# First keys earlier, ten-step lead, bias products in four column groups, and the clip as two GpSimd steps and one bf16 step

## The diff under test

The list of each engine is reordered ahead of the loop: the scale of the key weights comes before the levels of the activations; the context attention's division and the turning come after the first scores, and are done by ScalarE and, at steps 2 to 9 of the loop, TensorE, with the identity added by GpSimd. AHEAD goes from 14 to 10. The value products lie at steps -4 and -2. The bias product of 8 chunk rows by 512 columns becomes four products of 32 rows by 128 columns, one for each quarter of the partitions; its three bf16 parts then lie in the same quarter, and need no copies to other partitions. The negative maxima are transposed into the rows where the queries want them, and added by VectorE, where a DMA put them there before. The clip was one VectorE step in f32 between two steps of GpSimd; now GpSimd subtracts the magic number and takes the maximum with -1 into bf16, and VectorE takes the minimum with 1 in bf16. The stretch of the diff below leaves out declarations, DMA order and waits.

```diff
-AHEAD, LAG = 14, 4
+AHEAD, LAG = 10, 4
...
+        def pe_bias(pe, i, wT, b_row, sbc, bank):
             w = WEIGHTS[i]
...
+            pe.wait_ge(E("bias_wide"), 1)
+            pe.wait_ge(E(f"turned_in_{w}"), 16)
             pe.wait_ge(E("b_in"), 16 * len(BIASED))
...
+            pe.wait_ge(E("spread"), i + 1)
+            for k in range(KD):
+                for j in range(4):
+                    pe.matmul(bank[quarter(j), 0:P], bias_wide[:, k].rearrange("p r c -> p (r c)"), wT[:, k, block_of(j)],
+                              start=k == 0, stop=False)
+            for j in range(4):
+                pe.matmul(bank[quarter(j), 0:P], onesf[32 * i:32 * i + 1, 0:32], b_row[32 * i:32 * i + 1, block_of(j)],
+                          start=False, stop=True)
+            for j in range(4):
+                last = pe.matmul(bank[quarter(j), P:2 * P], sbc[:, i % 2, j, 0:32], identf[:], start=True, stop=True)
+            last.then_inc(E("bias_mm"), 1)
+        def dve_split(dve, i, bank):
+            dve.wait_ge(E("bias_mm"), i + 1)
             if i > 1:
...
+                dve.wait_ge(E("split_low"), i - 1)
+            link(dve, dve.tensor_scalar(b_tmp[:, i % 2, 1, :], bank[:, P:2 * P], x_dec.rtb_row[:], None, ALU.mult))
+            dve.tensor_tensor(b_tmp[:, i % 2, 0, :], bank[:, 0:P], b_tmp[:, i % 2, 1, :], ALU.mult).then_inc(E("split0"), 1)
...
+            act.activation(b_bf[:, i % 2, 0, :], b_tmp[:, i % 2, 0, :], ACT.Copy, scale=split[:, CB:CB + 1]).then_inc(E("split_high"), 1)
...
+            pool.tensor_tensor(b_tmp[:, i % 2, 1, :], b_tmp[:, i % 2, 0, :], b_bf[:, i % 2, 0, :], ALU.subtract).then_inc(E("split_rest"), 1)
...
+            act.activation(b_bf[:, i % 2, 1, :], b_tmp[:, i % 2, 1, :], ACT.Copy, scale=split[:, CB + 1:CB + 2]).then_inc(E("split_middle"), 1)
...
+            pool.tensor_tensor(bias_parts[WEIGHTS[i]][:], b_tmp[:, i % 2, 1, :], b_bf[:, i % 2, 1, :], ALU.subtract).then_inc(E("split_low"), 1)
...
+            pe.wait_ge(E("chunks"), 1)
             for k in range(KD):
                 pe.matmul(bank[:, 0:n], w_int[w][:, k, t * P:(t + 1) * P], n_T[:, k, 0:n], start=k == 0, stop=False)
-            pe.matmul(bank[:, 0:n], bias_parts[w][:, t * P:(t + 1) * P], chunk_of[:, 0:n], start=False, stop=True).then_inc(E("qk_mm"), 1)
+            pe.matmul(bank[:, 0:n], bias_parts[w][quarter(t), :], chunk_of[quarter(t), 0:n], start=False, stop=True).then_inc(E("qk_mm"), 1)
...
-            MISC_AT = {8 * g - 5: ("nm", g) for g in range(NG)}
-            MISC_AT.update({-10: ("q", 1), -7: ("k", 1), 13: ("q", 2), 15: ("k", 2), 29: ("q", 3), 31: ("k", 3)})
-            MISC_AT.update({min(16 * ct + 21, STEPS + LAG + 1): ("ctx", ct) for ct in range(KD)})
-            MISC_AT.update({9: ("total", 0), 33: ("total", 1)})
-            MISC_AT.update({1: ("turned", 0), 5: ("turned", 1), 7: ("turned", 2), 17: ("turned", 3)})
-            READ_BY = {"nm": lambda i: ("nm_T", i + 1), "q": lambda i: ("y", 2 * i + 1), "k": lambda i: ("y", 2 * i + 2),
+            MISC_AT = {8 * g - 2: ("nm", g) for g in range(NG)}
+            MISC_AT.update({-1: ("q", 1), 0: ("k", 1), 15: ("q", 2), 17: ("k", 2), 29: ("q", 3), 31: ("k", 3)})
+            MISC_AT.update({min(16 * ct + 23, STEPS + LAG + 1): ("ctx", ct) for ct in range(KD)})
+            MISC_AT.update({2: ("attn", 0), 4: ("attn", 1), 7: ("attn", 2), 9: ("attn", 3)})
+            MISC_AT.update({11: ("turned", 0), 13: ("turned", 1), 18: ("turned", 2), 20: ("turned", 3)})
+            MISC_AT.update({26: ("rows", 3), 10: ("total", 0), 33: ("total", 1)})
+            READ_BY = {"nm": lambda i: ("nm_added", i + 1), "q": lambda i: ("y", 2 * i + 1), "k": lambda i: ("y", 2 * i + 2),
                        "ctx": lambda i: ("ctx", i + 1), "total": lambda i: ("ws", i + 1),
-                       "turned": lambda i: ("turned", i + 1)}
+                       "turned": lambda i: ("turned", i + 1), "attn": lambda i: ("attn_T", i + 1),
+                       "rows": lambda i: ("row_out", 2)}
...
+            SUM_AT = dict(zip((2, 4, 6, 8, 10, 20, 22, 24, 26, 29, 31), range(5, LOOPED)))
             SUM_AT.update(zip((68, 69), range(LOOPED, LOOPED + 2)))
...
+            ROUND_AT = dict(zip((12, 14, 16, 18, 21, 23, 25, 27, 35, 37, 39, 41, 43, 45, 47, 49), range(LOOPED)))
+            W_V_AT, W_O_AT, O_SCALED_AT, X_AGAIN_AT = -5, 33, 29, 36
...
+                at = ROWS * j + HD * (1 - g % 2)
                 dve.wait_ge(E("s_mm"), m + 1)
...
+                if m == 0:
+                    dve.wait_ge(E("nm_clear"), 1)
+                if tile == 0 and g > 1:
+                    dve.wait_ge(E("nm_mm"), g - 1)
+                dve.tensor_reduce(neg_max[:, g % 2, qt, at:at + 1], s_bank[m % 3], AX.X, ALU.max, negate=True).then_inc(E("max"), 1)
             def pe_nm(pe, g):
                 pe.wait_ge(E("max"), 8 * g + 8)
...
+                for qt in range(QT):
+                    last = pe.transpose(misc[:, qt * P:(qt + 1) * P], neg_max[:, g % 2, qt, :], identf[:])
+                last.then_inc(E("nm_mm"), 1)
+            def dve_nm(dve, g):
+                q = heads_of["q"][g % 4]
                 dve.wait_ge(E("nm_mm"), g + 1)
...
+                dve.tensor_tensor(q[:], q[:], misc[:, 0:TQ], ALU.add).then_inc(E("nm_added"), 1)
             def pe_scores_T(pe, n, a):
                 g, tile = divmod(n, 8)
                 j, part = head_of(tile)
                 if tile == 0 and a == 0:
...
+                    pe.wait_ge(E("nm_added"), g + 1)
...
-            def dve_clip(dve, p):
-
-                dve.wait_ge(E("f_round"), p + 1)
-                dve.tensor_scalar(f_raw[:, p % RING, :], f_raw[:, p % RING, :], MAGIC - 1.0, MAGIC + 1.0,
-                                  ALU.max, ALU.min).then_inc(E("f_clip"), 1)
-
             def pool_int(pool, p):
-                pool.wait_ge(E("f_clip"), p + 1)
+                pool.wait_ge(E("f_round"), p + 1)
                 if p == 4:
                     pool.wait_ge(E("turned_mm"), KD)
-                pool.tensor_scalar(f_int_all[:, p, :], f_raw[:, p % RING, :], 1.0, -MAGIC, ALU.mult, ALU.add).then_inc(E("f_int"), 1)
+                pool.tensor_scalar(f_int_all[:, p, :], f_raw[:, p % RING, :], -MAGIC, -1.0, ALU.add, ALU.max).then_inc(E("f_wide"), 1)
+            def dve_one(dve, p):
+                dve.wait_ge(E("f_wide"), p + 1)
+                dve.tensor_scalar(f_int_all[:, p, :], f_int_all[:, p, :], 1.0, None, ALU.min).then_inc(E("f_int"), 1)
...
+            def act_divide(act, n):
+                act.wait_ge(E("e_rec"), 1)
+                act.activation(e_attn[:, n, :], e_attn[:, n, :], ACT.Copy, scale=e_rec[:, n:n + 1]).then_inc(E("e_divided"), 1)
+            def pool_own(pool, n):
+                own = e_attn[:, n, n * P:(n + 1) * P]
+                pool.wait_ge(E("e_divided"), n + 1)
+                pool.tensor_tensor(own, own, identf[:], ALU.add).then_inc(E("e_own"), 1)
+            def pe_attn(pe, n, bank):
+                pe.wait_ge(E("e_own"), KD)
+                for m in range(KD):
+                    last = pe.transpose(bank[:, m * P:(m + 1) * P], e_attn[:, m, n * P:(n + 1) * P], identf[:])
+                last.then_inc(E("attn_mm"), 1)
+            def act_attn(act, n, bank):
+                act.wait_ge(E("attn_mm"), n + 1)
+                act.copy(attn_T[:, n, :], bank).then_inc(E("attn_T"), 1)
...
                     for i in range(2):
...
+                        pool_split_rest(pool, i)
+                        pool_split_low(pool, i)
                     pool.wait_ge(E("parity_in"), 16)
                     for c in range(2):
                         pool_odd(pool, 0, c)
                     pool_weight_scaled(pool, 2)
+                    pool_split_rest(pool, 2)
+                    pool_split_low(pool, 2)
+                    pool.wait_ge(E("split_low"), 3)
+                    pool.tensor_tensor(v_parts[:], bias_parts["v"].unsqueeze(1).to_broadcast([P, 4, P]),
+                                       split[:, CB + 2:].unsqueeze(2).to_broadcast([P, 4, P]), ALU.mult).then_inc(E("v_parts"), 1)
+                    for n in range(KD):
+                        pool_own(pool, n)
                     pool_mix(pool, 1)
...
                     pool_mix(pool, 2)
                     for n in range(-AHEAD, STEPS + LAG + 9):
                         if n - PARTED["odd"] in MISC_AT and MISC_AT[n - PARTED["odd"]][0] in "qk":
                             pool_odd(pool, MISC_AT[n - PARTED["odd"]][1], "qk".index(MISC_AT[n - PARTED["odd"]][0]))
...
-                        if n == W_O_AT - 7:
+                        if n == O_SCALED_AT:
                             pool_weight_scaled(pool, 3)
-                        if n + 1 in ROUND_AT:
-                            pool_round(pool, ROUND_AT[n + 1])
-                        if n - 1 in ROUND_AT:
-                            pool_int(pool, ROUND_AT[n - 1])
+                        if n in ROUND_AT:
```

(141 more changed lines are left out.)

213 lines of the change are left out of this document (53 added, 160 removed).

## The program it belongs to

```python
result, ch_bias, n = _chunk_decompose(x)          # chunks of 64 tokens; bias = (max + min) / 2 of each
def proj(w_orig, w_dq_t, b):
    y = result @ w_dq_t + ch_bias @ w_orig.T      # the second product is the bias product
    return y[:n] + b
Q, K, V = proj(q...) * 16 ** -0.5, proj(k...), proj(v...)       # 32 heads of 16
probs = softmax(einsum('bqhd,bkhd->bhqk', Q, K))
ctx = einsum('bhqk,bkhd->bqhd', probs, V)
out = proj of _chunk_decompose(ctx) with o_weight
x = layernorm(x + out)
attention = softmax(einsum('bnd,bmd->bnm', query(ctx_1024), key(ctx_1024)))
x = layernorm(x + einsum('bln,bmn->blm', x, attention))
wq = clip(round(w / s), -1, 1)                    # ternary weights, s = mean(abs(w))
x = layernorm(x + ffn(x, wq...))                  # gate, up, down, with fwht before each
```

## Where the time went without the edit

| | |
|---|---|
| time, median of 3 runs | 267.78 us (266.35 to 268.3) |
| the profiled execution's own time | 256.53 us |
| its span, slowest core | 254.7 us (all cores 250.6 to 254.7) |
| busy | TensorE 203.0 us (80%), VectorE 171.1 (67%), ScalarE 129.0 (51%), GpSimd 87.8 (34%) |
| chain that ended last | starts at 176.9 us, TensorE 22% of the span |

### One profiled run, no edit

The page is one execution under the profiler, slowest core; times in us unless marked ns, Lnnn a source line. Parts: engine busy times, 40 slices in busy tenths (PEclk is TensorE's granted clock), DMA queues, the critical chain, the costliest instruction groups (busy, mean ns, idle before and its releaser), DMA issues. The chain is left out here.

```text
span 254.7 us, 3533 instructions; the slowest of 8 cores (250.6 to 254.7 us)
## 1 busy us (share of the span) xinstructions
PE 203.0 (80%) x1262; PEld 112.2 (44%) x1270; DVE 171.1 (67%) x325; ACT 129.0 (51%) x243; POOL 87.8 (34%) x86
## 2 busy tenths in 40 slices
PE   0005986926899989998889899987889899999970
PEld 0001132205323545555445455646555588749640
DVE  1835999879791646778987866556776464418863
ACT  0004446443512599767686335455994698502510
POOL 5270024266770420596553555510002940000000
PEclk9999999985755999999999959999599999999998
DMA  6999998750013020045550255240000003330011
GB/s 128 300 324 283 318 332 290 191 173 0 4 51 114 1 78 7 16 152 167 160 144 33 82 165 169 83 159 8 0 0 3 1 18 108 94 113 3 0 42 41
DMA packets 14008, 27.74 MB, mean 109 GB/s; under 512 B 1635, under 2 KB 5155, under 8 KB 13990
## 3 DMA queue, kind: packets, MB, share of 16 engines
q1 hardware_dynamic: 13990, 27.51, 34.8%
HBM read 24.86 MB, written 0.52 MB: 100 GB/s over the span
## 5 line engine op out<-in xcount | busy, mean ns | idle before, releaser
L464 DVE TENSOR_REDUCE neg_max<-banks 128x1 f32<-128x512 f32 x64 | 42.0, 683 | 15.1 <-PE banks L456 15.0
L503 ACT ACTIVATE probs<-banks 128x512 f32<-128x512 f32 x64 | 36.1, 603 | 27.9 <-PE banks L491 27.9
L456 PE MATMUL banks<-k_heads,q_heads 32*128 32x512 f32 x128 | 45.3, 722 | 2.4 <-DVE neg_max L464 2.1
L491 PE MATMUL banks<-q_heads,k_heads 32*128 32x256 f32 x256 | 40.6, 418 | 0.2 <-ACT probs L503 0.2
L585 POOL TENSOR_SCALAR f_raw<-f_raw,f_rec 128x1024 f32<-128x1024 f32 x24 | 27.1, 1138 | 12.7 <-DVE f_rec L580 12.7
L491 PEld LDWEIGHTS banks<-q_heads,k_heads 32*128 32x128 f32 x256 | 24.7, 192 | 6.0 <-ACT probs L503 2.3
L562 ACT ACTIVATE f_dump<-f_raw 128x1024 bf16<-128x1024 f32 x24 | 25.6, 1069 | 2.9 <-PEq L700 2.9
L598 POOL TENSOR_SCALAR f_int_all<-f_raw 128x1024 bf16<-128x1024 f32 x16 | 16.7, 1044 | 23.3 <-DVE f_raw L591 23.3
L516 PE MATMUL banks<-probs,v_st 128*32 128x256 f32 x256 | 21.1, 406 | 2.6 <-ACT pv_sb L524 1.4
L456 PEld LDWEIGHTS banks<-k_heads,q_heads 32*128 32x128 f32 x128 | 13.1, 204 | 16.2 <-DVE neg_max L464 9.0
L1075 POOL TENSOR_TENSOR rstd<-vare,half 128x1 f32<-128x1 f32 x2 | 1.1, 547 | 43.9 <-DVE vare L1338 43.9
(11 more groups left out here) (234 smaller groups left out, 402.7 us busy)
## 6 DMA issues: line engine op xcount, KB each, us to landing
f_raw<-in_ffn_dram SPq DMA_DIRECT2D x24, 512.0 KB, 4.5
f_raw<-hy SPq DMA_DIRECT2D x16, 128.0 KB
f_int_all<-in_xT_dram SPq DMA_DIRECT2D x4, 256.0 KB, 5.2
f_int_all<-in_q_dram SPq DMA_DIRECT2D x1, 1024.0 KB, 9.7
f_int_all<-in_qT_dram SPq DMA_DIRECT2D x1, 1024.0 KB, 12.5
f_int_all<-in_k_dram SPq DMA_DIRECT2D x1, 1024.0 KB, 13.8
f_int_all<-in_kT_dram SPq DMA_DIRECT2D x1, 1024.0 KB, 17.0
f_raw<-in_v_dram SPq DMA_DIRECT2D x1, 1024.0 KB, 10.6
```

Source lines behind the costliest of these rows:

```text
L456: pe.matmul(s_bank[m % 3], heads_of["q"][g % 4][row_tile(j), qt * P:(qt + 1) * P], heads_of["k"][g % 4][row_tile(j), :], start=True, stop= ...
L464: dve.tensor_reduce(neg_max[:, g % 2, at:at + 1], s_bank[m % 3], AX.X, ALU.max, negate=True).then_inc(E("max"), 1)
L491: return pe.matmul(st_bank[n % 3][:, a * TQ:(a + 1) * TQ], heads_of["k"][g % 4][row_tile(j), kt * P:(kt + 1) * P], heads_of["q"][g % 4][ro ...
L503: act.activation(probs[:, 2 * part:2 * part + 2, j, :], st_bank[n % 3].rearrange("p (a t) -> p a t", t=TQ), ACT.Exp).then_inc(E("exp"), 1)
```

## Forecast, written ahead of the run

Order was taken to bound the part up to the first scores, TensorE the loop after the first exponential. 22 us gained, less 10.6 us back, plus 1 us for the clock, gave about 12 us: 256 us, range 249 to 263.

## Timing with the edit

Change in run time: +6.9%.

The changed kernel took 275.32 us (median, 274.34 to 276.83), the kernel before 266.91 us in the same five rounds. The ratio is 1.069 with a 95% interval of 1.061 to 1.077: slower. In some executions, and in most of the kernel before (266 to 269 us), the cores of one or both dies show a lower clock and the time is longer; the ratio, the 256.5 to 258.8 us of the kernel before and the times of the experiments leave these out, except where a kernel has no others. So the loss is about 18 us.

A forecast was written before the change was run, and what follows sets the result against it.

The forecast's parts named there:

- The first scores: Ahead of the loop: scores follow y_k directly, keys some 1.5 us earlier; start at about 46 us, 17 us sooner than 63.2.
- The first exponential: End of the lead, where the loop begins: comes at about 66 us instead of 88.5 us, 22 us sooner.
- The lead: First scores to first exponential: 12 score tiles instead of 16, held by GpSimd's value-weight scaling and the split; 20 us, not 25.
- What comes back in the loop: TensorE-bound loop: added score tiles, attention turning, second key product, last row spread and maxima transposes cost 10.6 us; clock covers 1.
- the turning of the attention: TensorE's turning of the context attention, moved from before the first scores into the loop: adds 3.7 us there.
- The clip: In the loop, moved from VectorE's f32 to a bf16 step: changes nothing, as VectorE isn't the limit there.
- The rival that I named: Loop: late maxima or a lower clock make the kernel slower, about 272 us; chance of slower 0.04.
- stalls of the maxima: Maxima needed two steps after being made, added by VectorE, stall TensorE and ScalarE 3 us in each of eight groups.
- a lower clock: Rival's other half: the denser start lowers the granted clock through the loop; about 272 us, within the 0.04 for slower.
- The level: Whole kernel: the starting time, 267.8 us, from which the gain of about 12 us was subtracted to reach 256 us.
- the 9.6 us that come back: Loop: the 10.6 us of additional TensorE work less 1 us covered by the lead's clock of 0.75.
- the four divisions: Ahead of the first scores: VectorE's division of the context attention, taken as 5.9 us that delays them.

## Review

### Why the prediction was wrong

The prediction was 256 us, faster, range 249 to 263; measured was 275.3 us, 7% slower than the kernel before. The main cause is the clip's new step on GpSimd: an addition with a maximum took 3.67 us where a product with an addition took 1.04 us, sixteen times, and the loop waits for it. Point by point:

**The first scores.** Predicted: the first score tiles follow the projected keys of the first heads directly, and these keys come 1.5 us sooner, so the scores start at about 46 us instead of 63.2 us. Measured: 43.3 us, 1.7 us behind keys that came 5.6 us sooner (41.6 us instead of 47.2). The effect of the order was right; the gain on the keys was put too low.

**The first exponential.** Predicted: 66 us instead of 88.5 us, 22 us sooner, with a lead (from the first scores to the first exponential) of 20 us instead of 25. Measured: 70.0 us, 18.6 us sooner, and 73.1 us, 15.4 us sooner, in the kernel with the clip's operations put back, whose keys came at 44.8 us. The lead is the term that missed: it had fewer tiles, but took 26.7 us (43.3 to 70.0) and 26.6 us, and over all cores of both kernels 22.5 to 26.7 us, about as before. VectorE stood idle 3.5 us in it while TensorE's list held the bias product of the values, and 7.5 us while the value products waited for the value bias, whose three bf16 parts ScalarE and GpSimd finished only at 59.5 us.

**What comes back in the loop.** Predicted: 10.6 us of additional TensorE work, 1 us of it covered. With the clip's operations put back to multiply and add, the stretch from the first exponential to the end of the loop took 95.9 us (73.1 to 169.0) against 88.5 us before: 7.4 us came back. The term was right in sign and about 2 us too large; the turning of the attention, priced at 3.7 us, measured 2.6 us.

**The clip.** Predicted: it "changes nothing, as VectorE isn't the limit there". This is the step that failed, and it is the main cause of the outcome. I looked only at the engine that the work was taken from. The step that GpSimd kept, still one instruction over 128 x 1024 elements, went from 1.04 us (multiply, add) to 3.67 us (add, maximum). Sixteen of them made GpSimd busy 58.7 us instead of 16.7 us; with the rounding a piece took 4.9 us, and GpSimd was nearly full from 84 to 173 us. VectorE's minimum waited for it 24.2 us in sum, in one list with the row maxima and with the addition that the transposed scores need. With these operations alone changed back to multiply and add, everything else as in the changed kernel, it took 249.4 us; with the new clip alone in the kernel before it took 278.8 us against 257.5 us. None of the rows that the prediction rests on holds such a step of GpSimd, so its duration could not be read off them; but it was put at nothing without a price.

**The rival that I named.** I gave "slower" 4%, for stalls of the maxima or a lower clock. Slower it was, but neither of the two was the cause. The maxima did come late and the clock was low, 0.75 over the last 85 us of the loop. Both came with GpSimd's step: with it short, and the ten-step lead and the maxima's place in the loop unchanged, the clock from 110 us to the end of the loop was 0.94 and ScalarE's waits for scores fell from 51.8 to 29.8 us (27.9 us before). And with the new clip alone in the kernel before, the loop took 108.4 us on a core with a granted clock of 0.75 and 108.2 us on one with 0.91. In the changed kernel the slowest core may owe up to 3 us to its clock.

**The level.** I subtracted 12 us from 267.8 us. But the executions of the kernel before that the comparison rests on took 256.5 to 258.8 us, so the start of the sum was some 10 us too high; and the change without its clip takes 247.9 to 249.4 us, 8 to 10 us less and not 12. With the operations put back, 22 us at the first exponential were 15.4 us, and the 9.6 us that come back were 7.4 us. That 249.4 us would lie just inside the range is luck: it needs the start that was too high.

The Trainium skill's GPSIMD Engine Reference, § 4.1 Engine selection, advises VectorE for elementwise work and calls one-input work on GpSimd roughly line-rate. In this case that holds for multiply-then-add (1.04 us for 1,024 elements in each partition) and not for the other forms, 2.79 to 3.71 us; the measurement decides.

### What to carry to other kernels

Price each instruction by its operations as well as by its shape: on GpSimd a step of the same shape went from 1.04 to 3.67 us when multiply-and-add became add-and-maximum; to subtract a constant there, a multiplication by 1 ahead of the addition was the short form (1.05 us against 2.79 us). When work moves off an engine, price what the other engine is left with, sum it over the stretch of the loop where it lies (16 x 4.9 us, 78 us, where the same pieces spanned 58 us with the short step), and ask which lists wait behind it in order. When a change bundles an order and an operation, one run with the operation alone put back separates them.

### What the runs showed of the hardware that was not expected

GpSimd's tensor_scalar over 128 x 1024 from f32, mean us for one: multiply, add 1.05; add alone 2.79; add, add 3.64; add, maximum 3.67; multiply, maximum 3.71 (f32 out, the others bf16). Why only the first is short, no trace here shows.

Several tensor_scalar steps of VectorE ended only after the GpSimd step that ran when they came. VectorE's bf16 minimum has a median of 0.43 us; in the timeline of the changed kernel one took 4.72 us and ended 0.29 us after GpSimd's scaling of the output weights, which has two tensors as inputs, and one took 1.27 us and ended 0.29 us after a rounding, which has one:

```profile
124.14 4.50 POOL L718 TENSOR_TENSOR f_int_all<-f_int_all,xb_T 128x2048 f32<-128x2048 f32 x1
124.21 4.72 DVE L595 TENSOR_SCALAR f_int_all<-f_int_all 128x1024 bf16<-128x1024 bf16 x1 [0.92 <-POOL f_int_all L590]
...
147.77 1.11 POOL L582 TENSOR_SCALAR f_raw<-f_raw,f_rec 128x1024 f32<-128x1024 f32 x1
147.90 1.27 DVE L595 TENSOR_SCALAR f_int_all<-f_int_all 128x1024 bf16<-128x1024 bf16 x1 [1.34 <-POOL f_int_all L590]
```

It isn't so for every pair: two minima that began in the middle of an add-and-maximum step (at 91.1 and 118.0 us) took 0.42 and 0.43 us, and a reciprocal of VectorE in the middle of a two-input step of GpSimd (at 49.7 us) took 0.18 us.

In the kernel before, the four divisions that I read as 5.9 us of work (128 x 512 each, starting at 52.82 us) had such a neighbour, in its timeline:

```profile
53.14 4.53 POOL L698 TENSOR_TENSOR f_raw<-f_int_all,xb_T 128x2048 f32<-128x2048 f32 x1 [4.29 <-ACT xb_T L691]
```

One of the four took 4.72 us and the others 0.47 to 0.49 us, so some 4.2 us of the 5.9 us were this wait and not work.

The Trainium skill's GPSIMD Engine Reference, § 8 Key points, says that GpSimd shares its SBUF interfaces with VectorE, and that the two contend when VectorE's instruction is in a 2-port perf mode or has two SBUF inputs. VectorE's steps above have one tensor as input, so of the two it could only be the mode, which no trace here names. No run took this contention away, so what it costs in all stays open.
